# Attention values of two heads made in one product, with tokens standing in the array

## The chip, the cores and the metric

The kernel runs on one core of a Trainium2 chip. The metric is the device time of one execution in microseconds (us), as the median of several runs. TensorE (PE) multiplies, VectorE (DVE), ScalarE (ACT) and GpSimd (POOL) do the elementwise work, SyncE (SP) issues most transfers. Each engine takes its instructions strictly in the order in which they are written, and waits at semaphores.

## The reference, cut to what matters

```python
xn = layernorm(x)                                  # x: 2 x 512 x 512
q = rope((xn @ wq).reshape(B, S, 32, 128))
k = rope((xn @ wk).reshape(B, S, 8, 128))
v =      (xn @ wv).reshape(B, S, 8, 128)           # the values: the change is here
attn = softmax(mask(q k^T / sqrt(128)))            # causal, window of 128; 4 query heads share a key head
s = (attn v).reshape(B, S, 4096) @ wo
g = silu(ffn(xn))                                  # 512 -> 1792 -> 512, dequantised weights, gated
out = x + s * g
```

## The kernel before

**Arithmetic.** Every float32 operand of a product is split in a high and a low part (`hi`: ACT copies to the rounded type; `lo`: POOL or DVE subtracts). A product is then three passes on TensorE, `three_passes` (L36 to L40): high by low, low by high, high by high. In the profile nearly all products therefore stand on L38, L39 and L40, and are told apart by their operands.

**Order of the work.** A *unit* is one key head `g` (8 of them) and one batch row `b` (2), 16 units in all. A unit has four *tiles* `j` of 128 query tokens (64 tiles, numbered `n`). All five engines run through the same order of heads, written once in `over_heads`: head 0, a hardware loop over heads 1 to 6, head 7. In `body`, while the tiles of one unit go through softmax, TensorE makes the projections of the next unit ahead of time. A projection ("piece" `k`) is `project`: 12 matmuls of 512 columns with a 128 x 128 block of weights standing in the array and 512 transposed tokens (`xt_hi`, `xt_lo`) streaming past. Piece 0 is the key, 1 to 4 are the four query heads, 5 the value (`V_`). They use three PSUM banks in turn; `proj_drained` frees them.

**The value before.** With weights standing, the value comes out as head dimension by tokens. The attention product needs it the other way round, so DVE copies it to `v_t` (`drain_v`), TensorE turns it by four transposes of 128 x 128 (`turn_v`, L1079), ACT and DVE split the result (`hi_of_v` L1229, `lo_of_v` L1480).

**One tile on TensorE**, in order: `turn_probs` (four transposes of the normalised probabilities of tile n, L1099), in the last tile of a unit `turn_v` of the next unit, `scores` of tile n+1 (12 matmuls of 160 columns), a projection (`before`), `project_out` of tile n-1 (12 matmuls by `wo`), `weigh_values` of tile n (3 matmuls for the first tile of a unit, 6 for the others; operands `pt_hi`, `v_lo`), and a second projection (`after`) in tiles 0 and 1. Over the tiles 0 to 3 the pieces are (1, 2), (3, 4), 5, and the key of the unit after the next.

**What stands between scores and `turn_probs`.** For tile n+1: DVE `fold_and_max` (L1516, L1518, with L1524 more in the first tile of a unit, L1527), ACT `exps` (L1242, one per query head), DVE `invert` (L1532), ACT `normalise` (L1248, one per query head), each releasing one transpose. On DVE this stands behind `lo_of_o` of tile n-1 (L1544, waits for ACT's `hi_of_o`, which waits for `weigh_values`) and `unfold` of tile n (L1540). In the last tile `lo_of_v` stands between `fold_and_max` and `invert`:

```python
if ahead and j == QB - 1:
    lo_of_v(un, bn)
if more and not early:
    invert(n + 1)
```

The FFN follows; its first pieces already run within the last head. Its weights are prepared there by DVE (`dequantise`), ACT and POOL (L209).

Of the kernel before, what the change touches and what calls it, by code (L numbers as in the profile page):

```python
# [6 lines left out]
F32 = mybir.dt.float32  # L7
# [35 lines left out]
class Shared:  # L43
# [6 lines left out]
    def __init__(self, nc, ctx):  # L50
# [7 lines left out]
        self.w_hi = sb("w_hi", [P, 6, KT, P], F32R)  # L58
        self.w_lo = sb("w_lo", [P, 6, KT, P], F32R)
# [169 lines left out]
class Sums:  # L229
# [3 lines left out]

    STEPS = 10

    def __init__(self, nc, sh, sb):
        self.sh = sh

        self.t = sb("sum_t", [P, 4, 2, P])
        self.more = sb("sum_more", [P, 2, 2, P])  # L240
        self.hi = sb("sum_hi_part", [P, 4, 2, P], F32R)

    @staticmethod
    def column(g):
        return ((g + 3) & 3) * P
# [9 lines left out]
    def step(self, pool, g, k):  # L255


        x = lambda part, row, hf: self.tokens(part, g, row, hf)
        t1, t2, t3, t4 = (self.row(i) for i in range(4))
        first, second = self.more[:, 0, :, :], self.more[:, 1, :, :]  # L260
        to, a, b, op, needs = (
            (t1, x(0, 0, 1), x(0, 0, 0), ALU.subtract, None),
            (first, x(1, 0, 1), x(1, 0, 0), ALU.subtract, None),
            (t1, t1, first, ALU.add, 2),
            (t3, x(0, 1, 1), x(0, 0, 1), ALU.subtract, None),
            (second, x(1, 1, 1), x(1, 0, 1), ALU.subtract, None),
            (t3, t3, second, ALU.add, 5),
            (first, x(0, 1, 1), x(1, 1, 1), ALU.add, None),
            (t2, first, t1, ALU.subtract, 7),
            (second, x(0, 1, 0), x(1, 1, 0), ALU.add, None),  # L270
            (t4, second, t2, ALU.subtract, 9))[k]
        if needs is not None:
            pool.wait_ge(self.sh.sum_step, g * self.STEPS + (needs - self.STEPS))
        pool.tensor_tensor(to, a, b, op).then_inc(self.sh.sum_step, 1)
# [4 lines left out]
    def high(self, act, g, i):  # L279

        act.wait_ge(self.sh.sum_step, g * self.STEPS + ((6, 10)[i] - self.STEPS))
        act.activation(self.half(self.hi, i), self.half(self.t, i), ACT.Copy).then_inc(self.sh.sum_hi, 1)

    def low(self, pool, g, i):
        pool.wait_ge(self.sh.sum_hi, g * 2 + (i - 1))
        if i == 0:

            pool.wait_ge(self.sh.sum_step, g * self.STEPS + (8 - self.STEPS))
        pool.tensor_tensor(self.half(self.t, i).bitcast(F32R), self.half(self.t, i), self.half(self.hi, i).bitcast(F32),
                           ALU.subtract).then_inc(self.sh.sum_lo, 1)  # L290

    def store(self, eng, g):
        sh = self.sh
        eng.wait_ge(sh.sum_lo, g * 2)
        for dram, t in zip(sh.sums_dram, (self.hi, self.t)):
            part = t[:, :, :, :].rearrange("p a k c -> p (a k) c")
            part = part if t is self.t else part.bitcast(F32)
            eng.dma_start(dram[:, bass.ds(g, 1), :, :].rearrange("p g a c -> p (g a) c"), part).then_inc(sh.sums_out, 16)

    @staticmethod  # L300
    def load(eng, sh, which, part, rows):

        for c in range(512 // P):
            eng.dma_start(sh.sums_in_sbuf[which][:, :, c * P:(c + 1) * P],
                          sh.sums_dram[part][:, 1 + c, rows, :]).then_inc(sh.sums_in, 16)

    def stored(self, eng, g):

        eng.wait_ge(self.sh.sums_out, g * 32)


class Seven:
# [9 lines left out]
    def __init__(self, nc, sh, fw, sb, sem):  # L322
# [17 lines left out]
        self.t_lo = [sb("t_lo_first", [P, 2, 2, 512], F32R)]  # L340

        self.copies = sb("copies", [P, 3, 512])
        self.gate_row = sb("gate_row", [P, 512])
        self.t_lo.append(sb("t_lo_second", [P, 2, 2, 512], F32R))
        self.acc = sb("ffn_acc", [P, TT, HID])
        self.gate2 = sb("gate2", [P, 512])
# [172 lines left out]
    def add_gate2(self, dve, blk):  # L519
        dve.wait_ge(self.copied, 3 * blk + 3)  # L520
        wait(dve, self.seven_silu, 2 * blk - 1)
        dve.tensor_tensor(self.gate2[:, :], self.bank(self.C), self.copies[:, 2, :], ALU.add).then_inc(self.added, 1)
# [5 lines left out]
    def silu_gate2(self, act, blk):  # L528
        act.wait_ge(self.added, 3 * blk + 2)
        wait(act, self.seven_mid, 2 * blk)  # L530
        act.activation(self.sh.tables[:, 1, :], self.gate2[:, :], ACT.Silu).then_inc(self.seven_silu, 1)
# [17 lines left out]
def ffn_block(nc, sh, fw, x, out, sem):  # L549
# [5 lines left out]
    with ExitStack() as ctx:  # L555
# [85 lines left out]
        def high_parts(act):  # L641
# [51 lines left out]
            for t in range(TT - 1):  # L693
                act.wait_ge(acc_done, TT * (PAIRS - 1) + t + 1)
                wait(act, gated, t - 3)
                act.activation(gate_of(t), acc[:, t, :], ACT.Silu).then_inc(gate_done, 1)
            for i, half in enumerate(HALVES):
                act.wait_ge(acc_done, TT * PAIRS + i)
                wait(act, gated, TT - 4 + i)
                act.activation(gate_of(TT - 1 + i)[:, half], acc[:, TT - 1, half], ACT.Silu).then_inc(gate_done, 1)  # L700

        def low_parts(pool):
# [23 lines left out]
            for t in range(TT - 1):  # L726
# [3 lines left out]
                pool.tensor_tensor(res[:, t, :], acc[:, t, :], res[:, t, :], ALU.add).then_inc(joined, 1)  # L730

        def sums(dve):
            def accumulate(after, t):
                dve.wait_ge(down_ready, after * TT + (t + 1 - TT))
                if after == 1:
                    dve.tensor_copy(acc[:, t, :], ps_down[:, t % 4, :]).then_inc(acc_done, 1)
                else:
                    dve.tensor_tensor(acc[:, t, :], ps_down[:, t % 4, :], acc[:, t, :], ALU.add).then_inc(acc_done, 1)

            def gate(t):  # L740
                dve.wait_ge(gate_done, t + 1)
                dve.tensor_tensor(acc[:, t, :], gate_of(t), sh.y[:, t, :], ALU.mult).then_inc(gated, 1)
# [46 lines left out]
            for i, half in enumerate(HALVES):  # L789
                dve.wait_ge(down_ready, PAIRS * TT + i)  # L790
                dve.tensor_tensor(acc[:, t, half], ps_down[:, (t + i) % 4, half], acc[:, t, half], ALU.add).then_inc(acc_done, 1)
# [13 lines left out]
def attention_block(nc, sh, fw, x, wq, wk, wv, wo, cos_in, sin_in, shown_in, absent_in, keep_in, ident_in, sem):  # L805


    K_, Q_, V_, WO_ = 0, 1, 5, 6
    NPIECE = 10
# [9 lines left out]
    PROJ = 7  # L819

    SUMMED = 3
    TURN = 6
    with ExitStack() as ctx:
# [7 lines left out]
        v_t = sb("v_t", [P, SEQ])  # L831
        v_hi = sb("v_hi", [P, 2, QB, P], F32R)
        v_lo = sb("v_lo", [P, 2, QB, P], F32R)
# [17 lines left out]
        made_sums = Sums(nc, sh, sb)  # L851
# [48 lines left out]
        v_drained = sem("v_drained")  # L900
# [24 lines left out]
        def over_heads(eng, body):  # L925

            body(0, False)
            with eng.Fori(1, NKV - 1) as g:
                body(g, False)
            body(NKV - 1, True)  # L930
# [12 lines left out]
        def load_weight(eng, g, p):  # L943
            s = p % RING
            wait(eng, w_split, g * NPIECE + (p - RING + 1))
            if p >= WO_:
                src = wo[bass.ds(g * (GQ * P) + (p - WO_) * P, P), :]
                dst = raw[s][:, :]
            else:
                w, col = (wk, g * P) if p == K_ else (wv, g * P) if p == V_ else (wq, g * (GQ * P) + (p - Q_) * P)  # L950
                src = w[:, bass.ds(col, P)].rearrange("(k p) c -> p k c", p=P)
                dst = raw[s][:, :].rearrange("p (k c) -> p k c", k=KT)
            eng.dma_start(dst, src).then_inc(raw_in[s], 16)

# [13 lines left out]
        def split_target(g, p):  # L968
            if p < WO_:
                flat = lambda w: w[:, p, :, :].rearrange("p k c -> p (k c)")  # L970
                return flat(w_hi), flat(w_lo)
            half = (g & 1) * (GQ * HID)
            at = bass.ds(half + (p - WO_) * HID, HID)
            return wo_hi[:, at], wo_lo[:, at]

        def weight_hi(act, g, p):
            act.wait_ge(raw_in[p % RING], g * 32 + (p // RING + 1) * 16)
            act.activation(split_target(g, p)[0], raw[p % RING][:, :], ACT.Copy).then_inc(w_hi_done, 1)  # L978

        def weight_lo(pool, g, p):  # L980
            pool.wait_ge(w_hi_done, g * NPIECE + (p + 1))
            hi, lo = split_target(g, p)
            pool.tensor_tensor(lo, raw[p % RING][:, :], hi.bitcast(F32), ALU.subtract).then_inc(w_split, 1)  # L983
# [3 lines left out]
        SPLIT_AT = {(0, 0): (0,), (0, 1): (1,), (0, 2): (2,), (0, 3): (3, 4), (1, 0): (5,), (1, 1): (6,),  # L987
                    (1, 2): (7, 8), (1, 3): (9,)}
# [13 lines left out]
        def before(g, b, j):  # L1002
            return ((2, 4, 5) if first_unit(g, b) else (1, 3, 5))[j]

        def after(g, b, j):
            return ((3, None, None) if first_unit(g, b) else (2, 4, None))[j]

        def left(g, b, j):

            return ((1, 3, None) if first_unit(g, b) else (None, 2, 4))[j]  # L1010
# [5 lines left out]
        BANK = ((0, 1, 2, 0, 1, 2, 0), (1, 2, 0, 1, 2, 0, 1))  # L1016

        FREE = ((-1, 0, -2), (-2, -1, 0))
        bank = lambda b, k: ps_proj[:, BANK[b][k], :]
        GROUP = TT // 2  # L1020

        def moves(sp):
# [4 lines left out]
            for p in range(2):  # L1027
                load_weight(sp, 0, p)
# [6 lines left out]
            for p in range(2, NPIECE):  # L1035
                load_weight(sp, 0, p)

            def body(g, last):
                if not last:
                    for p in range(NPIECE):  # L1040
                        load_weight(sp, g + 1, p)
# [4 lines left out]
            sp.wait_ge(sh.sums_out, (NKV - 2) * 32)  # L1046

            sp.wait_ge(w_split, NKV * NPIECE)
# [14 lines left out]
        def products(pe):  # L1063
            def project(g, unit, b, k):
                wait(pe, w_split, g * NPIECE + (k + 1))
                wait(pe, proj_drained, unit * PROJ + (k - 2 if k >= 3 else FREE[b][k]))
                for t in range(KT):
                    cols = slice(b * SEQ, (b + 1) * SEQ)
                    last = three_passes(pe, bank(b, k), (w_hi[:, k, t, :], w_lo[:, k, t, :]),
                                        (xt_hi[:, t, cols], xt_lo[:, t, cols]), t == 0, t == KT - 1)  # L1070
                last.then_inc(proj_ready, 1)

            def turn_v(unit, b):
                if isinstance(unit, int) and unit == 0:
                    pe.wait_ge(v_drained, 1)
                else:
# [636 lines left out]
```

## Time and profile before

| | |
|---|---|
| median of 3 runs (lowest, highest) | 873.48 us (872.38, 873.61) |
| the profiled execution: its own time, its span | 873.48 us, 871.0 us |
| TensorE's mean granted clock | 0.999 |
| PE busy | 861.2 us, 99% of the span, 4340 matmuls |
| weight loads (PEld), beside the matmuls | 725.6 us, 83% |
| DVE, POOL, ACT busy | 674.5, 577.2, 493.5 us |

Times in the rows are microseconds from the span's start; the time of an execution is 2.5 us more than its span. Matmuls are pipelined: the duration of one (390 ns for 512 columns) covers its way through the array, and the next starts before it ends. What a matmul takes of the engine is the distance from its start to the next start.

### The profile page before, as it was taken

Reading aid. Unit: us, or ns where it says so; the run is one execution under the profiler, and the core shown is the slowest. Engines: PE = TensorE matmul, PEld = TensorE weight load, DVE = VectorE, ACT = ScalarE, POOL = GpSimd, SP = SyncE. Lnnn points to the kernel's source line nnn. Section 1 sums busy time; section 2 is a strip of 40 time slices with the busy share of each in tenths; the row PEclk is TensorE's granted clock in tenths of the full one; section 3 lists DMA queues with packets and bytes.
Section 4 is the critical chain, followed back from the end, with each engine's and each line's share of the span. In section 5 each row is a group of like instructions: output and inputs, shape, how many; then the busy total and the mean of one; then the engine's idle time right before and its main releaser. Section 6 shows DMA issues by size and latency. Waiting matters only on the chain.

```text
span 871.0 us, 14447 instructions
## 1 busy us (share of the span) xinstructions
PE 861.2 (99%) x4340; PEld 725.6 (83%) x4340; DVE 674.5 (77%) x1264; ACT 493.5 (57%) x1322; POOL 577.2 (66%) x500
## 2 busy tenths in 40 slices
PE   8999999999999999999999999999999999999997
PEld 7888888888888888888888888888888888888886
DVE  8877777877686877877776877778665888989876
ACT  5766565655656566656556555665564444444443
POOL 4665566666675776667666757764446887888865
PEclk9999999999999999999999999999999999999999
DMA  8111110131003012100311020116374564655542
GB/s 263 38 49 37 36 39 25 26 97 36 25 14 106 24 36 90 30 24 24 96 36 36 24 85 24 36 48 159 85 212 120 144 179 132 177 150 167 161 133 96
DMA packets 94851, 72.25 MB, mean 83 GB/s; under 512 B 4192, under 2 KB 80480, under 8 KB 94816
## 3 DMA queue, kind: packets, MB, share of 16 engines
q1 hardware_dynamic: 94096, 70.70, 27.6%
q10 hardware_dynamic: 720, 1.11, 0.4%
q8 instruction: 18, 0.29, 0.1%
q14 instruction: 17, 0.14, 0.1%
HBM read 63.41 MB, written 8.39 MB: 82 GB/s over the span
## 4 chain that ended last, share of the span: by engine, by line
PE 91%; DVE 5%; ACT 2%; DMA 1%; POOL 1%; issue 1%; SPq 0%; DVEq 0%
PE ps L38 29%; PE ps L39 29%; PE ps L40 29%; PE ps L1099 3%; PE ps L1079 1%; ACT probs L1242 1%; DMA work<-L_attn_wv 1%; DVE ps L1507 1%; DMA y<-L_attn_x 0%; DVE work L1503 0%; DVE work L1502 0%; DVE work L1509 0%; POOL w_lo L983 0%; POOL pt_lo L1373 0%; DVE xt_lo L1471 0%
## 5 line engine op out<-in xcount | busy, mean ns | idle before, releaser
L38 PE MATMUL ps<-xt_hi,w_lo 128*128 128x512 f32 x412 | 164.5, 399 | 0.4 <-POOL w_lo L209 0.4
L39 PE MATMUL ps<-xt_lo,w_hi 128*128 128x512 f32 x412 | 161.5, 392 | 0.0
L40 PE MATMUL ps<-xt_hi,w_hi 128*128 128x512 f32 x412 | 160.7, 390 | 0.0
L1373 POOL TENSOR_TENSOR pt_lo<-kept,pt_hi 128x512 fp32r<-128x512 f32 x112 | 142.8, 1293 | 24.9 <-ACT pt_hi L1253 24.6
L1368 POOL TENSOR_TENSOR q_lo<-work,q_hi 128x512 fp32r<-128x512 f32 x63 | 81.3, 1292 | 90.9 <-ACT q_hi L1225 90.9
L1242 ACT ACTIVATE probs<-ps,neg_max 128x128 f32<-128x128 f32 x256 | 90.7, 366 | 42.8 <-DVE neg_max L1527 42.8
L1253 ACT ACTIVATE pt_hi<-kept 128x512 fp32r<-128x512 f32 x112 | 69.2, 633 | 65.6 <-DVE kept L1540 65.6
L38 PE MATMUL ps<-wo_hi,o_lo 128*128 (+1 forms) x256 | 99.8, 390 | 0.1
L40 PE MATMUL ps<-wo_hi,o_hi 128*128 (+1 forms) x256 | 99.6, 389 | 0.0
L39 PE MATMUL ps<-wo_lo,o_hi 128*128 (+1 forms) x256 | 99.6, 389 | 0.0
L40 PEld LDWEIGHTS ps<-xt_hi,w_hi 128*128 128x128 f32 x412 | 77.5, 188 | 17.4
L1248 ACT ACTIVATE probs<-probs,inv 128x128 f32<-128x128 f32 x256 | 81.6, 390 | 17.8 <-DVE inv L1532 17.8
L38 PEld LDWEIGHTS ps<-xt_hi,w_lo 128*128 128x128 f32 x412 | 77.6, 188 | 15.4 <-POOL w_lo L209 0.7
L39 PEld LDWEIGHTS ps<-xt_lo,w_hi 128*128 128x128 f32 x412 | 77.6, 188 | 13.9
L1225 ACT ACTIVATE q_hi<-work 128x512 fp32r<-128x512 f32 x64 | 40.5, 633 | 80.7 <-DVE work L1509 79.8
L1540 DVE TENSOR_TENSOR kept<-ps,keep_sb 128x512 f32<-128x512 f32 x112 | 72.6, 684 | 15.7 <-PE ps L1099 15.6
L1544 DVE TENSOR_TENSOR o_lo<-ps,o_hi 128x512 fp32r<-128x512 f32 x64 | 44.3, 692 | 50.2 <-ACT o_hi L1257 50.2
L983 POOL TENSOR_TENSOR w_lo<-work,w_hi 128x512 fp32r<-128x512 f32 x48 | 61.5, 1289 | 26.8 <-ACT w_hi L978 16.7
L38 PE MATMUL ps<-k_hi,q_lo 128*128 128x160 f32 x256 | 73.5, 287 | 0.7 <-DVE xt_lo L1471 0.7
L39 PE MATMUL ps<-k_lo,q_hi 128*128 128x160 f32 x256 | 70.3, 275 | 0.0
L40 PE MATMUL ps<-k_hi,q_hi 128*128 128x160 f32 x256 | 70.2, 274 | 0.0
L1368 POOL TENSOR_TENSOR k_lo<-work,k_hi 128x512 fp32r<-128x512 f32 x16 | 20.8, 1298 | 63.0 <-ACT k_hi L1225 63.0
(174 smaller groups left out, 2234.7 us busy)
## 6 DMA issues: line engine op xcount, KB each, us to landing
work<-L_attn_wq SPq DMA_DIRECT2D x32, 256.0 KB, 2.8
work<-L_attn_wo SPq DMA_DIRECT2D x32, 256.0 KB, 2.7
work<-L_ffn_gate_w SPq DMA_DIRECT2D x14, 256.0 KB, 3.7
work<-L_ffn_gate_z SPq DMA_DIRECT2D x14, 256.0 KB, 4.6
work<-L_ffn_gate_s SPq DMA_DIRECT2D x14, 256.0 KB, 5.8
work<-L_ffn_up_w SPq DMA_DIRECT2D x14, 256.0 KB, 2.9
work<-L_ffn_up_z SPq DMA_DIRECT2D x14, 256.0 KB, 4.0
work<-L_ffn_up_s SPq DMA_DIRECT2D x14, 256.0 KB, 4.5
```

What stands on the lines that cost most here:

```text
L38: pe.matmul(out, stat[1], mov[0], start=first, stop=False, skip_group_check=grown)
L39: pe.matmul(out, stat[0], mov[1], start=False, stop=False, skip_group_check=grown)
L40: return pe.matmul(out, stat[0], mov[0], start=False, stop=last, skip_group_check=grown)
L983: pool.tensor_tensor(lo, raw[p % RING][:, :], hi.bitcast(F32), ALU.subtract).then_inc(w_split, 1)
L1225: act.activation(rope_target(b, i)[0], by_group(row_of(unit, b, i), i), ACT.Copy).then_inc(rope_hi, 1)
L1242: act.activation(in_halves(probs[:, h, :], h), by_key(folded_scores(h), h), ACT.Exp, bias=neg_max[:, h:h + 1], accum_out=total[:, h:h + 1] ...
L1248: act.activation(probs[:, h, :], probs[:, h, :], ACT.Copy, scale=inv[:, h:h + 1]).then_inc(probs_ready, 1)
L1253: act.activation(pt_hi[:, w, :], kept[:, w, :], ACT.Copy).then_inc(pt_hi_done, 1)
L1368: pool.tensor_tensor(lo, by_group(row_of(unit, b, i), i), hi.bitcast(F32), ALU.subtract).then_inc(rope_split, 1)
L1373: pool.tensor_tensor(pt_lo[:, w, :], kept[:, w, :], pt_hi[:, w, :].bitcast(F32), ALU.subtract).then_inc(pt_split, 1)
L1540: dve.tensor_tensor(grouped(kept[:, w, :]), grouped(ps_pt), seen, ALU.mult).then_inc(kept_done, 1)
L1544: dve.tensor_tensor(o_by_group(o_lo), ps_o.rearrange("p (g h c) -> p g h c", g=NG, h=GQ), o_by_group(o_hi).bitcast(F32), ALU.subtract).the ...
```

## The change

The values of two heads `g` (even) and `g + 1` are made together, with 128 tokens standing and the weights of both heads streaming (256 columns), so that they come out tokens by head dimension. There is no `v_t`, no `drain_v`, no `turn_v`. Each batch row of a pair of heads has two pieces, 5 and 6, of 24 matmuls each. They are made only ahead of units of even heads (`par` 0); units of odd heads have pieces 0 to 4 alone. So a body whose next unit has values makes pieces (1, 2), (3, 4), (5, 6), key over its tiles, and one whose next unit has none makes (1, 2), (3, 4), key, nothing. Bodies of the first sort are (even head, b 0) and (odd head, b 1).

```diff
+        def uses(g, par, b):
+            return g * 12 + ((0, 7), (2, 7))[par][b]
@@ project
+                if k >= V_:
+                    for t in range(2):
+                        tile = slice(b * SEQ + (2 * (k - V_) + t) * P, b * SEQ + (2 * (k - V_) + t + 1) * P)
+                        for c in ks:
+                            last = three_passes(pe, out[:, t * 2 * P:(t + 1) * 2 * P], (xt_hi[:, c, tile], xt_lo[:, c, tile]),
+                                                [values_weights(w)[:, c, :] for w in (w_hi, w_lo)], c == 0, c == KT - 1)
@@ which piece stands where
+        def with_values(par, b):
+            return par == b
+        def before(g, par, b, j):
+            if first_unit(g, b):
+                return (2, 4, 5)[j]
+            return (1, 3, 5)[j] if with_values(par, b) else (1, 3, None)[j]
+        def after(g, par, b, j):
+            if first_unit(g, b):
+                return (3, None, 6)[j]
+            return (2, 4, 6)[j] if with_values(par, b) else (2, 4, None)[j]
@@ TensorE's body
-                        if ahead and j == QB - 1:
-                            turn_v(un, bn)
...
-                        if ahead and j < QB - 1:
-                            project(gn, un, bn, before(g, b, j))
-                        elif not last:
-                            project(g + 1, unit + 2, b, 0)
+                        if ahead and j < QB - 1 and before(g, par, b, j):
+                            project(gn, pn, bn, before(g, par, b, j))
+                        elif not last and j == (QB - 1 if with_values(par, b) else QB - 2):
+                            project(g + 1, 1 - par, b, 0)
@@ DVE's body (ACT's hi_of_v moves likewise)
-                        if ahead and j == QB - 1:
-                            lo_of_v(un, bn)
+                        if ahead and j == QB - 1 and with_values(par, b):
+                            lo_of_v(gn, bn, 1)
                         if more and not early:
                             invert(n + 1)
...
-                        if ahead and j == 2:
-                            drain_v(un, bn)
+                        if ahead and j == 2 and with_values(par, b):
+                            lo_of_v(gn, bn, 0)
@@ when the weights of the next head are split (before: one table with 10 pieces)
+        SPLIT_AT = (
+            {(0, 0): (0,), (0, 1): (1, 2), (0, 2): (3,), (0, 3): (4, 5), (1, 0): (6,), (1, 1): (7, 8), (1, 2): (9,), (1, 3): (10,)},
+            {(0, 0): (0,), (0, 1): (1,), (0, 2): (2,), (0, 3): (3, 4), (1, 1): (5,), (1, 2): (6, 7), (1, 3): (8,)})
@@ the order of heads
+            for g in range(2):
+                body(g, g, False)
+            with eng.Fori(1, NKV // 2 - 1) as pair:
+                body(pair * 2, 0, False)
+                body(pair * 2 + 1, 1, False)
+            body(NKV - 2, 0, False)
+            body(NKV - 1, 1, True)
```

Beside this, 11 weight pieces are split for an even head and 9 for an odd one (10 each before). `Sums`, work for the FFN that POOL and ACT do between the tiles, runs in the four heads of the loop (six before), with operands formed in another order, in rows of `work` that were free. The FFN's sums lie in two tensors instead of one, and one of its operations writes in place instead of to a row of its own.

## Rows read from the trace of the kernel before

**Rows 1.** The page: busy time by engine, a group of weight loads.

```profile
PE 861.2 (99%) x4340; PEld 725.6 (83%) x4340; DVE 674.5 (77%) x1264; ACT 493.5 (57%) x1322; POOL 577.2 (66%) x500
...
L40 PEld LDWEIGHTS ps<-xt_hi,w_hi 128*128 128x128 f32 x412 | 77.5, 188 | 17.4
```

**Rows 2.** What TensorE waited for: us in total, times, longest.

```profile
PE ps L1167 <- DVE q_hi L1560: 1.5, 1, 1.5
...
PE ps L38 <- DVE xt_lo L1471: 0.7, 1, 0.7
```

**Rows 3.** Timeline of TensorE, tile 3 of head 3, b 0, into tile 0.

```profile
302.63 0.60 PE L1099 MATMUL ps<-ident_sb,probs 128*128 128x128 f32 x4
...
303.42 0.32 PE L38 MATMUL ps<-k_hi,q_lo 128*128 128x160 f32 x1
...
304.80 0.43 PE L38 MATMUL ps<-xt_hi,w_lo 128*128 128x512 f32 x1
...
307.60 0.39 PE L38 MATMUL ps<-wo_hi,o_lo 128*128 x1
...
310.32 0.39 PE L38 MATMUL ps<-pt_hi,v_lo 128*128 128x512 f32 x1
...
311.69 0.60 PE L1099 MATMUL ps<-ident_sb,probs 128*128 128x128 f32 x4
312.04 0.32 PE L38 MATMUL ps<-k_hi,q_lo 128*128 128x160 f32 x1
...
318.97 0.41 PE L38 MATMUL ps<-pt_hi,v_lo 128*128 128x512 f32 x1
```

**Rows 4.** Timeline of TensorE, the end: matmuls of 256 columns.

```profile
863.70 0.28 PE L38 MATMUL ps<-w_hi,mid_lo 128*128 128x256 f32 x1
...
864.41 0.28 PE L38 MATMUL ps<-w_hi,mid_lo 128*128 128x256 f32 x1
```

**Rows 5.** Timeline of DVE, the same tile 3.

```profile
303.45 0.69 DVE L1544 TENSOR_TENSOR o_lo<-ps,o_hi 128x512 fp32r<-128x512 f32 x1 [1.30 <-ACT o_hi L1257]
304.06 1.28 DVE L1540 TENSOR_TENSOR kept<-ps,keep_sb 128x512 f32<-128x512 f32 x2
...
309.28 0.69 DVE L1480 TENSOR_TENSOR v_lo<-ps,v_hi 128x512 fp32r<-128x512 f32 x1 [2.07 <-ACT v_hi L1229]
309.88 0.17 DVE L1532 RECIPROCAL inv<-total 128x4 f32<-128x4 f32 x1
```

**Rows 6.** Timeline of ACT, the same tile.

```profile
307.25 0.37 ACT L1242 ACTIVATE probs<-ps,neg_max 128x128 f32<-128x128 f32 x1 [1.24 <-DVE neg_max L1527]
```

**Rows 7.** Timeline of POOL, tile 0 behind it.

```profile
317.45 1.31 POOL L1373 TENSOR_TENSOR pt_lo<-kept,pt_hi 128x512 fp32r<-128x512 f32 x1
```

**Rows 8.** Timeline of ACT, last head.

```profile
618.37 1.27 ACT L1248 ACTIVATE probs<-probs,inv 128x128 f32<-128x128 f32 x4
...
629.24 1.28 ACT L1248 ACTIVATE probs<-probs,inv 128x128 f32<-128x128 f32 x4 [0.84 <-DVE inv L1532]
...
634.08 0.37 ACT L1242 ACTIVATE probs<-ps,neg_max 128x128 f32<-128x128 f32 x1 [0.44 <-DVE neg_max L1527]
...
635.84 1.28 ACT L1248 ACTIVATE probs<-probs,inv 128x128 f32<-128x128 f32 x4 [0.25 <-DVE inv L1532]
```

**Rows 9.** Timeline of TensorE, last head, b 0: scores of three tiles, one late turn.

```profile
612.16 0.32 PE L38 MATMUL ps<-k_hi,q_lo 128*128 128x160 f32 x1
...
621.24 0.32 PE L38 MATMUL ps<-k_hi,q_lo 128*128 128x160 f32 x1
...
629.70 1.20 PE L1099 MATMUL ps<-ident_sb,probs 128*128 128x128 f32 x4
...
630.67 0.31 PE L38 MATMUL ps<-k_hi,q_lo 128*128 128x160 f32 x1
```

**Rows 10.** Timeline of TensorE, the start: first value, first scores.

```profile
27.40 0.48 PE L38 MATMUL ps<-xt_hi,w_lo 128*128 128x512 f32 x1
...
31.05 0.31 PE L38 MATMUL ps<-k_hi,q_lo 128*128 128x160 f32 x1 [0.68 <-DVE xt_lo L1471]
```

More of the change, by code:

```diff
@@ L850, in attention_block @@
         keep = sb("keep_sb", [P, 2, P])
-        made_sums = Sums(nc, sh, sb)
+        made_sums = Sums(sh)
         neg_max = sb("neg_max", [P, GQ])
@@ L1000, in row_of, with left, roped_beside @@
             return roped_first[i % 4] if isinstance(unit, int) and unit == 0 else roped[:, (5 * b + i) % 2, :]
[L1002 to L1010, printed above, removed]
+        def with_values(par, b):
[8 more added lines that the diff above has]
+            return (2, 4, 6)[j] if with_values(par, b) else (2, 4, None)[j]
+        def left(g, par, b, j):
+            if first_unit(g, b):
+                return (1, 3, None)[j]
+            return (None, 2, 4)[j]
+        def roped_beside(g, par, b, j):
+            i = before(g, par, b, j) if j < QB - 1 else None
+            return i if i is not None and i < V_ else None
         def first_unit(g, b):
             return isinstance(g, int) and (g, b) == (0, 0)
-        BANK = ((0, 1, 2, 0, 1, 2, 0), (1, 2, 0, 1, 2, 0, 1))
-        FREE = ((-1, 0, -2), (-2, -1, 0))
-        bank = lambda b, k: ps_proj[:, BANK[b][k], :]
+        bank = lambda par, b, k: ps_proj[:, (uses(0, par, b) + k) % 3, :]
+        values = lambda at: at.rearrange("p (t h c) -> p t h c", t=2, h=2)
         GROUP = TT // 2
@@ L1063, in products, with project @@
         def products(pe):
[L1064 to L1067, printed above, removed]
-                    cols = slice(b * SEQ, (b + 1) * SEQ)
[L1069 to L1076, printed above, removed]
-                    pe.wait_ge(proj_drained, unit * PROJ + TURN)
-                for t in range(QB):
-                    last = pe.transpose(bank(b, TURN)[:, t * P:(t + 1) * P], v_t[:, t * P:(t + 1) * P], ident[:, :])
-                last.then_inc(proj_ready, 1)
+            def project(g, par, b, k, ks=range(KT)):
+                if ks[0] == 0:
+                    wait(pe, w_split, pieces(g, par) + (k + 1 if k < V_ else V_ + 2))
+                    wait(pe, proj_drained, uses(g, par, b) + (k - 2))
+                out = bank(par, b, k)
+                if k >= V_:
[4 more added lines that the diff above has]
+                                                [values_weights(w)[:, c, :] for w in (w_hi, w_lo)], c == 0, c == KT - 1)
+                else:
+                    cols = slice(b * SEQ, (b + 1) * SEQ)
+                    for t in ks:
+                        last = three_passes(pe, out, (w_hi[:, k, t, :], w_lo[:, k, t, :]),
+                                            (xt_hi[:, t, cols], xt_lo[:, t, cols]), t == 0, t == KT - 1)
+                if ks[-1] == KT - 1:
+                    last.then_inc(proj_ready, 1)
             def scores(n, unit, b, j):
@@ L1170, in products @@
             project_first()
-            for k in range(1, TURN):
+            for k in range(1, V_ + 2):
                 if k == V_:
@@ L1177, in products, with body @@
             scores(0, 0, 0, 0)
-            turn_v(0, 0)
             pe.wait_ge(xt_done, TT)
-            project(0, 1, 1, 0)
-            project(0, 1, 1, 1)
-            def body(g, last):
+            project(0, 0, 1, 0)
+            project(0, 0, 1, 1)
+            def body(g, par, last):
                 for b in range(2):
@@ L1337, in body @@
                         behind = first_unit(g, b) and j == 1
-                        if ahead and j < 2 and not behind:
-                            hi_of_roped(un, bn, before(g, b, j))
+                        if ahead and roped_beside(g, par, b, j) and not behind:
+                            hi_of_roped(gn, pn, bn, before(g, par, b, j))
+                        if ahead and j == 2 and with_values(par, b):
+                            hi_of_v(gn, bn, 0)
                         if not last and j == QB - 1:
-                            hi_of_roped(unit + 2, b, 0)
+                            hi_of_roped(g + 1, 1 - par, b, 0)
                         if last:
@@ L1393, in low_parts, with body @@
             pool.memset(y[:, TT - 1, :], 0.0).then_inc(y_zeroed, 1)
-            for p in range(WO_, WO_ + 2):
-                weight_lo(pool, 0, p)
-            def body(g, last):
+            for p in range(WO_[0], WO_[0] + 2):
+                weight_lo(pool, 0, 0, p)
+            def body(g, par, last):
                 for b in range(2):
@@ L1472, in lo_of_x, with lo_of_v @@
                                       xt_hi[:, :, t * P:(t + 1) * P].bitcast(F32), ALU.subtract).then_inc(xt_done, 1)
-            def drain_v(unit, b):
-                dve.wait_ge(proj_ready, unit * PROJ + (V_ + 1))
-                dve.tensor_copy(v_t[:, :], bank(b, V_)).then_inc(proj_drained, 1)
-            def lo_of_v(unit, b):
-                dve.wait_ge(v_hi_done, unit + 1)
-                dve.tensor_tensor(v_lo[:, b, :, :], bank(b, TURN).rearrange("p (t c) -> p t c", t=QB),
-                                  v_hi[:, b, :, :].bitcast(F32),
-                                  ALU.subtract).then_inc(proj_drained, 2 if isinstance(unit, int) and unit == 0 else 1)
+            def lo_of_v(g, b, part):
+                dve.wait_ge(v_hi_done, g * 2 + (2 * b + part + 1))
+                dve.tensor_tensor(v_lo[:, b, 2 * part:2 * part + 2, :, :], values(bank(0, b, V_ + part)),
+                                  v_hi[:, b, 2 * part:2 * part + 2, :, :].bitcast(F32), ALU.subtract).then_inc(proj_drained, 1)
             def rope_first(i):
-                half, at = P // 2, bank(0, i)
+                half, at = P // 2, bank(0, 0, i)
                 dve.wait_ge(proj_ready, i + 1)
@@ L1581, in sums, with body @@
             lo_of_x(1, range(2, GROUP))
+            lo_of_v(0, 0, 0)
+            lo_of_v(0, 0, 1)
             fold_and_max(0, 0, 0)
-            lo_of_v(0, 0)
             invert(0)
-            rope(1, 1, 0)
-            def body(g, last):
+            rope(0, 0, 1, 0)
+            def body(g, par, last):
                 for b in range(2):
```

323 lines of the change are left out of this document (164 added, 159 removed).

## Prediction, before the change was run

> **What bounds the kernel now.** I read the page first: PE is busy for 861.2 us of 871.0 [rows 1]. Next the table of what PE waited for: it has six entries of one wait each, the largest 1.5 us at the very start, the next that matters here 0.7 us before the first scores [rows 2]. So TensorE sets the end, and two things count: how long each matmul holds it, and whether the other engines still deliver in time if it has less to do. For the first I take distances from start to start in the timeline, since durations overlap. For the second I follow one passage from the last tile of a unit to the first tile of the next through DVE, ACT and POOL [rows 3, 5 to 7].
>
> **The products.** A projection of 12 matmuls of 512 columns holds PE from 304.80 to 307.60, 2.80 us [rows 3]. The four transposes of a value: from `turn_probs` to scores 302.63 to 303.42 is 0.79 us with them, 311.69 to 312.04 is 0.35 us without [rows 3], so `turn_v` costs 0.44 us. The new matmuls have 256 columns. Before has twelve such, in the kernel's last product: six steps from 863.70 to 864.41, 0.118 us each [rows 4]. Bounds: the 160-column scores go at (304.80 - 303.42) / 12 = 0.115 us with their start-up [rows 3]; upwards I allow the 0.006 us a matmul by which a projection in the attention (2.80 / 12 = 0.233) is slower than an output product there ((310.32 - 307.60) / 12 = 0.227), so 0.124. I take 0.118, the same shape.
> Over the kernel 16 value projections go (16 x 2.80 = 44.8 us), 384 matmuls of 256 columns come (384 x 0.118 = 45.3; 44.2 to 47.6), and 16 turns go (7.0). With PE busy throughout that is 6.5 us less.
>
> A weight load lasts 188 ns in the rows [rows 1], but in the rows of 256 columns a load and a matmul come every 118 ns [rows 4], so loads overlap. The Trainium skill, "Perfetto Trace Analysis", section "Identifying the Most-Contended Engine", says that matmul busy time is a bad measure of TensorE, and that the busy share of LDWEIGHTS should be used. By that rule the change goes the wrong way: the loads are 83% busy already and 128 more come (192 for the products less 64 of the turns). If they bound at their duration, 384 x 0.188 us would make the sum 27 us worse; the spacing in the rows contradicts it.
>
> **What each passage costs.** A body whose next unit has values ("with") holds 48 x 0.118 = 5.68 us of values in tile 2 where it had 2.80, and has no turn: +2.44 us. Its last tile still has the key to cover softmax, and with piece 6 behind `weigh_values` DVE finishes `lo_of_o` before the turn, so I expect no wait there. There are seven such bodies that are not the start: heads 0, 2, 4, 6 with b 0 and 1, 3, 5 with b 1. 7 x 2.44 = +17.1.
>
> A body whose next unit has none ("without") loses the value's 2.80 us and the turn's 0.44. Tile 2 gets the key in the value's place and keeps its length. Tile 3 is left with turn 0.35, scores 1.38, `project_out` 2.72, `weigh_values` 1.37 (311.69 - 310.32): 5.82 us from turn to turn [rows 3]. What must happen in it elsewhere? From the turn at 302.63, DVE does `lo_of_o` at 303.45, which waits for the preceding tile's output, `unfold` from 304.06 for 1.28 us, then the folds and maxima; ACT starts the exponentials at 307.25, 4.62 us after the turn [rows 5, 6]. None of this waited for scores, which end at 304.80 plus their way through the array, nor for the turn of the value: it stands in the order of DVE, and stays. From the exponentials on the value's split goes (`v_lo` after 2.07 us of waiting, 309.28, [rows 5]); the last head's second unit shows the rest without it: exponentials 634.08, `normalise` 635.84, 1.76 us [rows 8]. And the one late turn of before shows the end: `normalise` 629.24, turn 629.70, 0.46 us, then scores 630.67, 0.97 us behind the turn and not 0.35, because each transpose waits for its head [rows 8, 9]. So the turn can start 4.62 + 1.76 + 0.46 = 6.84 us after the last, and scores at 7.81. PE would be there after 5.82 and have scores at 6.17. That is a wait of 1.64 us in each passage; the cover that hid it was the key's 2.80 us. The tile from turn to next scores was 312.04 - 302.63 = 9.41 [rows 3], and becomes 7.81: -1.60 and not -3.24. Seven such bodies (heads 0, 2, 4, 6 with b 1; 1, 3, 5 with b 0): 7 x -1.60 = -11.2.
>
> What is late next: in tile 0 behind it, POOL's `pt_lo` stands behind `lo` of the key and two weight pieces. It ended at 317.45 + 1.31 = 318.76, 8.88 us after `invert` (309.88), and PE used it at 318.97, without slack to speak of [rows 3, 5, 7]. Now `invert` is 0.68 us before the turn (0.46 from `normalise` to the turn, the 0.17 that `invert` takes, and 0.05 to pass it on, an estimate), not 1.81 (311.69 - 309.88), so `pt_lo` ends 6.16 + 8.88 = 15.04 after the old turn; PE is at `weigh_values` at 7.81 + (318.97 - 312.04) = 14.74. With the semaphore some 0.4 us of waiting, in the three bodies of heads 1, 3, 5 with b 0, where tile 3 splits two pieces; the others split one and escape: +1.1 (0 to 2.8 if all seven wait).
>
> **The last head, b 0,** has nothing in tiles 2 and 3. From scores of tile 2 (612.16) to the scores behind tile 3 (630.67) it takes 18.51 us [rows 9]. Scores of tile 3 then depend on `normalise`, which stands behind a query's rotation: 618.37 + 0.46 + 0.97 = 619.80 in place of 621.24 [rows 8, 9], -1.44 of 3.24. In tile 3 the late turn (0.97 less 0.35) goes, since `lo_of_v` leaves its chain, and the FFN's first product may wait a little for its weight: about -0.4, estimated. Together -1.8.
>
> **The start.** From the first value to scores is 31.05 - 27.40 = 3.65 us, 0.68 of it waiting [rows 10]. Two pieces take 5.68 and cover that wait: +2.0; the turn goes: +1.6.
>
> Costed at nothing: `drain_v`'s 16 copies leave DVE (77% busy), which had time. The weight pieces are the same in number and are loaded five ahead. Fewer `Sums` steps free POOL where PE does not wait. The FFN's new addresses change no instruction's shape. The longer loop body: tiles in the loop and outside it have equal lengths in before.
>
> **Sum:** +17.1 - 11.2 + 1.1 - 1.8 + 1.6 = +6.8 us. The profiled execution took 873.48 us, which is also the median, so 880.3 us. With the bounds of the pace (-1.2, +2.3), the wait in `weigh_values` (-1.1, +1.7) and the last head (1 either way) the likeliest case runs from 877 to 884.
>
> **Rivals.**
> (a) *The wait is not there*: ACT and DVE catch up in tile 3 because they have less to do, and the whole saving stays. The sum without any wait: +17.1 - 7 x 3.24 - 3.9 (last head, its old wait gone too) + 1.6 = -7.9, so 865.6 us, faster. For it: PE's table of waits is nearly empty now. Against it: 4.62 us of the chain is DVE's order behind the preceding tile, which the change does not touch. It decides from a wait of under 7.9 / 8 = 1.0 us a passage.
> (b) *A wait of half the size or a little more*, if DVE's folds come forward since nothing else of the value stands in ACT's and DVE's queues: at 0.8 to 1.2 us in eight passages the sum is -1.5 to +1.7, so 872 to 875 us. For it: the first exponential was not critical before and may have had slack on the way, though `unfold`, folds and maxima stand close behind each other [rows 5, 6].
> (c) *More waits*: 0.124 us a matmul and a late `pt_lo` everywhere, also a weight piece that comes late where two are split at one tile: 884 to 888.
> (d) *Loads bind* (the rule above): 384 x (0.188 - 0.118) = +27 us more, about 907.
>
> **Chances.** My forecast 0.73; (a) 0.09; (b) 0.11, of it 0.04 faster, 0.05 the same, 0.02 slower; (c) 0.06; (d) 0.01. A measurement of this kernel tells a change of about 0.2% (1.7 us) from none. Faster 0.13, same 0.05, slower 0.82. The range 873 to 885 leaves out (a), most of the faster part of (b), half of (c), and (d): under 0.2.
>
> **What would show it.** Turns of `probs` that last 1.20 us in place of 0.60 behind every body without values, perhaps with a wait for ACT's `normalise` in PE's table; 7.8 us from the turn of tile 3 to the scores behind the next. The matmuls of 256 columns every 0.118 us, the transposes of `v_t` gone. Tiles 2 of bodies with values about 2.9 us longer. The first scores at about 33.1. I am wrong if turns in those passages come under 6.5 us after the last (then (a) or (b)), or if the new matmuls go slower than 0.124 us, or if PE waits in a body with values.

## The result, and the profile after

The changed kernel takes 881.64 us, the median of 4 runs (880.88 to 882.42), against 873.53 (872.38 to 873.61) for the kernel before on the same chip: 0.9% slower, ratio 1.010 (95% interval 1.0088 to 1.0113). The forecast was 880.3, with a range of 873 to 885. The profiled execution took 882.42 us, its span 880.6, so 9.6 us more than before (871.0). Its time is 1.8 us more than its span, where before it was 2.5 us, for a reason that no row shows: the times of the two profiled executions differ by 8.9 us.

The page's first part, engine by engine:

```profile
PE 865.5 (98%) x4468; PEld 730.6 (83%) x4468; DVE 665.9 (76%) x1249; ACT 490.5 (56%) x1317; POOL 557.7 (63%) x476
```

What PE waited for (us in total, times, longest):

```profile
PE ps L38 <- POOL pt_lo L1417: 4.3, 11, 0.6
PE ps L1139 <- ACT probs L1291: 2.1, 4, 1.0
PE ps L1209 <- DVE q_hi L1601: 1.5, 1, 1.5
```

Before, PE's table held six single waits [rows 2]. Now two repeated ones lead it: `turn_probs` (L1139) for `normalise`, and `weigh_values` for POOL's `pt_lo`. The prediction named both, but `pt_lo` for another place: it expected that wait in tile 0 behind the bodies of heads 1, 3 and 5 with b 0, and eight of the eleven listed here stand in tile 3 of the even heads (see below). They add up to 6.4 us, which is not what the passages lost: a turn that starts on time but gets its four heads one after the other is busy, not waiting. So the tile lengths must be read, from turn to turn.

Timeline of PE after, tile 3 of head 3, b 0, into tile 0 and on to its `weigh_values` (start, length), the place of [rows 3]:

```profile
307.87 0.60 PE L1139 MATMUL ps<-ident_sb,probs 128*128 128x128 f32 x4
...
308.23 0.32 PE L38 MATMUL ps<-k_hi,q_lo 128*128 128x160 f32 x1
...
309.61 0.44 PE L38 MATMUL ps<-wo_hi,o_lo 128*128 128x512 f32 x1
...
312.43 0.39 PE L38 MATMUL ps<-pt_hi,v_lo 128*128 128x512 f32 x1
...
314.69 1.20 PE L1139 MATMUL ps<-ident_sb,probs 128*128 128x128 f32 x4 [0.40 <-ACT probs L1291]
315.77 0.31 PE L38 MATMUL ps<-k_hi,q_lo 128*128 128x160 f32 x1
...
322.97 0.50 PE L38 MATMUL ps<-pt_hi,v_lo 128*128 128x512 f32 x1
```

Timeline of ACT after, the same tile, the place of [rows 6]:

```profile
312.49 0.37 ACT L1285 ACTIVATE probs<-ps,neg_max 128x128 f32<-128x128 f32 x1 [1.23 <-DVE neg_max L1568]
...
314.24 1.28 ACT L1291 ACTIVATE probs<-probs,inv 128x128 f32<-128x128 f32 x4 [0.24 <-DVE inv L1573]
```

From the turn at 307.87 the exponentials start after 4.62 us, `normalise` after 6.37, the next turn after 6.82, and scores after 7.90. The prediction had 4.62, 6.38, 6.84 and 7.81. The turn lasts 1.20 us and not 0.60, as expected, since it follows `normalise` head by head.

Timelines of PE after, the matmuls of 256 columns at the start and the first scores, the place of [rows 10]:

```profile
27.59 0.36 PE L38 MATMUL ps<-w_hi,xt_lo 128*128 128x256 f32 x1
...
33.42 0.24 PE L38 MATMUL ps<-k_hi,q_lo 128*128 128x160 f32 x1
```

That is 5.83 us where it was 3.65 [rows 10]; the first turn of values, which followed, is gone, and up to the first turn of `probs` 1.9 us are lost.

**The account.** Each passage is the distance between turns of `probs`, here and before, both from profiled executions:

| place | forecast, us | measured, us |
|---|---|---|
| start, to the first turn | +1.6 | +1.9 |
| seven bodies with values | +17.1 | +17.5 |
| seven bodies without, with the tile behind each | -11.2 + 1.1 | -6.3 (four even heads) - 3.4 (three odd) = -9.7 |
| last head, b 0 | -1.8 | -1.1 |
| jump of the loop, before head 4 | 0 | +0.9 |
| sum | +6.8 | +9.5 of the span's +9.6 |

The rest of the kernel keeps its length: from the last turn to the end it takes 218.9 us in both.

Of the four timed runs two show a mean granted clock of 0.996 (882.42 and 882.32) and two 0.998 and 0.999 (880.88 and 880.97). The profiled one has a stretch at half clock, in the last head (that row above). In the two runs at the higher mean clock the change costs some 7.4 us, and the forecast is out by 0.6. In the rows no term came out below its forecast, and together they are 2.7 us above it; that the time lies nearer is in part luck, since 0.7 us of it is the smaller distance between time and span.

### The profile page after: what moved, and what is told of

Same layout as the page of the kernel before. It is cut to its first block, busy times and chain, and to the rows that moved or that the text cites. A ratio compares the mean times of both kernels' runs of the same rounds, so it can differ in the third digit from the quotient of the medians.

```text
span 880.6 us, 13957 instructions
## 1 busy us (share of the span) xinstructions
PE 865.5 (98%) x4468; PEld 730.6 (83%) x4468; DVE 665.9 (76%) x1249; ACT 490.5 (56%) x1317; POOL 557.7 (63%) x476
## 4 chain that ended last, share of the span: by engine, by line
PE 58%; POOL 19%; issue 16%; DVE 4%; ACT 2%; POOLq 0%; DVEq 0%; ACTq 0%
PE ps L38 18%; PE ps L39 18%; PE ps L40 18%; POOL pt_lo L1417 6%; POOL q_lo L1412 4%; POOL work L272 3%; POOL w_lo L1007 2%; POOL wo_lo L1007 2%; PE ps L1139 2%; POOL k_lo L1412 1%; PE ps L1209 1%; POOL work L287 1%; ACT probs L1285 1%; DVE ps L1548 1%; DVE kept L1581 1%
## 5 line engine op out<-in xcount | busy, mean ns | idle before, releaser
L38 PE MATMUL ps<-xt_hi,w_lo 128*128 128x512 f32 x348 | 138.2, 397 | 0.0
L39 PE MATMUL ps<-xt_lo,w_hi 128*128 128x512 f32 x348 | 136.1, 391 | 0.0
L40 PE MATMUL ps<-xt_hi,w_hi 128*128 128x512 f32 x348 | 135.7, 390 | 0.0
L38 PE MATMUL ps<-wo_hi,o_lo 128*128 128x512 f32 x256 | 101.1, 395 | 0.1
L39 PE MATMUL ps<-wo_lo,o_hi 128*128 128x512 f32 x256 | 100.5, 393 | 0.0
L40 PE MATMUL ps<-wo_hi,o_hi 128*128 128x512 f32 x256 | 100.1, 391 | 0.0
L40 PEld LDWEIGHTS ps<-xt_hi,w_hi 128*128 128x128 f32 x348 | 65.4, 188 | 14.4
L38 PEld LDWEIGHTS ps<-xt_hi,w_lo 128*128 128x128 f32 x348 | 65.5, 188 | 12.3
L39 PEld LDWEIGHTS ps<-xt_lo,w_hi 128*128 128x128 f32 x348 | 65.5, 188 | 11.9
```

Source lines behind the costliest of these rows:

```text
L38: pe.matmul(out, stat[1], mov[0], start=first, stop=False, skip_group_check=grown)
L39: pe.matmul(out, stat[0], mov[1], start=False, stop=False, skip_group_check=grown)
L40: return pe.matmul(out, stat[0], mov[0], start=False, stop=last, skip_group_check=grown)
```

## The experiments

Theory C is the prediction's: a tile without a projection holds too little work for PE to cover softmax's chain through DVE and ACT, so the saved work comes back as waiting. Rival P: the matmuls of 256 columns, with twice the weight loads, cost it. Rival O: the longer loop body does.

**1. The key back in the last tile.** Tile 2 of a body without values is now the empty one; the values stay as in the change.

```
- elif not last and j == (QB - 1 if with_values(par, b) else QB - 2):
+ elif not last and j == QB - 1:
      project(g + 1, 1 - par, b, 0)
```

> In bodies without values the key goes back to the last tile, and tile 2 has no projection. Theory C (cover): the loss of the change is the wait at turn_probs in a tile with too little of TensorE's work behind scores. Then the wait only moves, from tile 3 to tile 2, where the rotation of query 4 stands before the inverse: turn to turn 7.0 us there as in the last head of after, scores 0.6 us late, tile 3 some 9.2 us, and tile 0 behind it near the 10.7 us of before. Sum for the three tiles 26.9 in place of 26.7 (even head) and 27.3 (odd head), so 878 to 883. Rival P (products): the 384 matmuls of 256 columns and their doubled weight loads cost the time; then 881.6 too, but tile 2 without projection takes 5.8 us and tile 3 8.6.

Measured: 885.69 us (884.73 to 886.5), 1.0138 (1.0121 to 1.0155). The wait moved into tile 2, with the size expected: 7.00 us from turn to turn. The time was expected at 878 to 883, so the size was missed. PE around the late turn, and the granted clock in that stretch (windows: us, busy time and instructions of PE, PEld, DVE, ACT, POOL, then PEclk, DMA share, GB/s):

```profile
300.91 0.60 PE L1139 MATMUL ps<-ident_sb,probs 128*128 128x128 f32 x4
...
307.91 1.21 PE L1139 MATMUL ps<-ident_sb,probs 128*128 128x128 f32 x4 [0.92 <-ACT probs L1290]
...
310.80 0.71 PE L38 MATMUL ps<-xt_hi,w_lo 128*128 128x512 f32 x1
...
312.16 0.63 PE L38 MATMUL ps<-xt_hi,w_lo 128*128 128x512 f32 x1
```

```profile
308.00:310.00 2.00, 2.00 (x13) 1.48 (x13) 0.75 (x2) 1.74 (x5) 1.10 (x2) 0.98 0.00 0
310.00:312.00 2.00, 2.00 (x8) 1.81 (x8) 1.97 (x7) 1.23 (x2) 1.82 (x2) 0.50 0.03 8
312.00:314.00 2.00, 2.00 (x7) 1.56 (x7) 0.97 (x3) 0.96 (x6) 2.00 (x3) 0.66 0.36 131
314.00:316.00 2.00, 2.00 (x11) 1.62 (x10) 1.04 (x3) 1.75 (x9) 1.24 (x2) 1.00 0.00 0
```

Behind a wait of 0.92 us and transposes that come spread over 1.21 us, the granted clock falls to 0.50, the 1.2 GHz of the two levels, and matmuls of 512 columns come 0.45 us apart (310.80 to 312.16, three steps) and not 0.23. The profile has this behind three of the seven such turns: the tile behind, which holds the key, is there 10.98 to 11.00 us long, 1.9 us longer than before. Behind the other four, after the same wait, it is 9.34 to 9.44, near the 9.2 expected. Three times 1.6 us is 4.8 us; without it the profiled execution, 886.39 us, would come to some 881.6 us (an estimate), inside the expectation. All four runs have a mean granted clock of 0.994 to 0.996. So a wait of this sort can be followed by a second cost, in the clock; why it is so behind three and not behind four, these runs don't show.

**2. The key in two halves.** Two of its six steps in tile 2, four in tile 3, so that no tile is empty.

```
- elif not last and j == (QB - 1 if with_values(par, b) else QB - 2):
+ elif not last and with_values(par, b) and j == QB - 1:
      project(g + 1, 1 - par, b, 0)
+ elif not last and not with_values(par, b) and j >= QB - 2:
+     project(g + 1, 1 - par, b, 0, range(2) if j == QB - 2 else range(2, KT))
```

> In bodies without values the key's product is cut in two: six matmuls in tile 2, six in tile 3. Nothing else changes, TensorE's work is the same to the matmul. Theory C: both tiles then have 5.82 + 1.40 = 7.2 us of work against a chain of 7.0 and 6.8, so no wait of size is left; 13 us of waits in seven passages go, 867 to 871, which is below before. Rival P: 881 to 882, unchanged. Rival O (the longer loop body and its instruction fetch cost it): unchanged too.

Measured: 873.63 us (873.46 to 874.52, 10 runs), 1.0005 (0.9995 to 1.0014). The products are those of the changed kernel, matmul for matmul; only the place of part of the key differs, and 8.0 us are back. That speaks for C and against P and O as the main cause. But 867 to 871 was expected, so 3 to 7 us are missing. PE in head 2, b 1, tiles 2 and 3:

```profile
258.59 0.60 PE L1139 MATMUL ps<-ident_sb,probs 128*128 128x128 f32 x4
...
265.84 0.96 PE L1139 MATMUL ps<-ident_sb,probs 128*128 128x128 f32 x4
...
273.60 0.60 PE L1139 MATMUL ps<-ident_sb,probs 128*128 128x128 f32 x4
```

The turn of 265.84 still lasts 0.96 us: the chain of tile 2 has not quite caught up. The two tiles save 1.39 and 1.30 us on before, where PE's work alone would save 1.40 and 1.84: some 0.55 us in each of seven passages, 3.9 us in all. Experiments 5 to 7 look for more of it, one place each.

**3. The key early everywhere.** In bodies with values too the key goes into tile 2, so that their tile 3 is empty as well.

```
- elif not last and j == (QB - 1 if with_values(par, b) else QB - 2):
+ elif not last and not with_values(par, b) and j == QB - 2:
      project(g + 1, 1 - par, b, 0)
  ...                                        # behind the second projection (`after`):
+ if not last and with_values(par, b) and j == QB - 2:
+     project(g + 1, 1 - par, b, 0)
```

> The suspected cost is doubled: in bodies with values the key goes to tile 2 as well, behind piece 6, so that every last tile is without a projection. Theory C: in seven more passages tile 2 gains 2.8 us and tile 3 falls not by 2.8 but from 8.6 to 7.8 (its chain holds the value's split too), and scores come 0.6 us late: about +2.6 us each, 896 to 902. Rivals P and O: 881 to 882.

Measured: 902.37 us (899.23 to 903.31), 1.032 (1.0296 to 1.0345), just above the 896 to 902 expected. The same products in another order cost another 20.7 us. PE's waits, now in the bodies with values too:

```profile
PE ps L1139 <- ACT probs L1292: 11.4, 11, 2.4
...
PE ps L38 <- POOL pt_lo L1418: 4.1, 11, 0.6
```

Against before a passage with values has some +5.75 us in tile 2, -1.85 in tile 3 (only -0.56 ahead of the loop's jump), and +0.6 to +1.2 in the tile behind, or +2.2 to +3.5 in the three tiles where the granted clock fell to 0.50 again.

**4. Five matmuls more in the empty tile.** Their result is read by nobody; the output stays the same.

```
+ elif not last and not with_values(par, b) and j == QB - 1:
+     pe.wait_ge(proj_drained, uses(g + 1, 1 - par, b) - 1)
+     for _i in range(5):
+         pe.matmul(bank(1 - par, b, 1), xt_hi[:, 0, 0:P], xt_hi[:, 0, 0:SEQ], ...)
```

> Five matmuls of 512 columns that nobody reads are added between scores and project_out in tile 3 of the seven bodies without values, 5 x 0.227 = 1.14 us each, 7.9 us of TensorE's time in all. Theory C: they run inside the wait of 1.5 us and cost nothing, 880 to 883. Rival P, TensorE without spare time: 889 to 890.

Measured: 881.33 us (881.04 to 882.24), 1.009 (1.0073 to 1.0107): the time of the changed kernel. The tile of head 3, b 0, for comparison with the one shown above:

```profile
307.60 0.60 PE L1139 MATMUL ps<-ident_sb,probs 128*128 128x128 f32 x4
...
309.34 1.37 PE L1244 MATMUL ps<-xt_hi 128*128 128x512 f32 x5
...
314.66 0.97 PE L1139 MATMUL ps<-ident_sb,probs 128*128 128x128 f32 x4
315.50 0.31 PE L38 MATMUL ps<-k_hi,q_lo 128*128 128x160 f32 x1
```

From turn to scores it is 7.90 us, as without them (315.77 - 307.87): the turn starts 0.24 us later and is that much shorter. Five matmuls of 0.227 us in seven tiles, 7.9 us of work, cost nothing: the end of this tile is set by the chain through DVE and ACT (in the even heads by POOL as well, see below). This is the plainest evidence for C.

**5 to 8. What experiment 2 still lacked.** Each of 5 to 7 adds one edit to experiment 2, and 8 has all three. In 5, seven unread matmuls stand in tile 2 of the last head, b 0, which has no projection of its own. In 6 the heads are unrolled. In 7 the two-piece splits are moved, so that POOL's `pt_lo` has no second piece ahead of it in the odd passages.

```
  # 5
+ if last and b == 0 and j == QB - 2:
+     pe.wait_ge(proj_drained, uses(g, par, 1) + 4)
+     for _i in range(7):
+         pe.matmul(bank(par, 1, 0), xt_hi[:, 0, 0:P], xt_hi[:, 0, 0:SEQ], ...)
  # 6, in place of the four heads written out and the loop over two pairs
+ for g in range(NKV):
+     body(g, g % 2, g == NKV - 1)
  # 7, in SPLIT_AT[0]
- (0, 3): (4, 5), (1, 0): (6,), (1, 1): (7, 8), (1, 2): (9,), (1, 3): (10,)
+ (0, 3): (4,), (1, 0): (5,), (1, 1): (6, 7), (1, 2): (8, 9), (1, 3): (10,)
```

> On the key cut in halves: in tile 2 of the last head's first unit, where TensorE waits 1 us and its transposes come one by one, seven matmuls that nobody reads are added (1.6 us). In after and with the halves the granted clock was at half for some 3.5 us in the tile behind that wait, in those runs whose mean clock is 0.996. If the wait brings the clock down, the fall is gone, the tile behind is 1.7 us shorter, and the spread between runs with it: 872.0 in place of 873.6. If it has another cause (a dequantisation, transfers), 873.6 to 874.2.

> On the key cut in halves: the eight heads are written out, there is no loop. In after, once, at the start of head 4, where the loop jumps back, DVE sits 2.35 us without a cause in the profile, and a tile is 0.9 us longer. If the jump is the cause, that goes: 872.7 in place of 873.6. If code is what costs, more code makes it slower, 874 or more.

> On the key cut in halves: for even heads only one weight piece is split in tile 3 of b 0, the later ones move on. POOL then starts the low part of the probabilities of the next tile 0 some 1.3 us sooner, and the wait of TensorE for it behind bodies of odd heads (0.4 us each, three of them) goes: 872.4 in place of 873.6. If those waits have another cause: 873.6.

> The halves with all three edits of e5, e6 and e7: if each of them does what it is expected to do, 1.6 + 0.9 + 1.2 us less than the halves alone, 869.9, below the kernel before. If only the clock counts, 872.

Measured, 11 runs each beside 33 of the kernel before (872.8 us):

| | us | ratio (interval) |
|---|---|---|
| 5 | 873.85 (873.52 to 874.85) | 1.001 (1.0001 to 1.0019) |
| 6 | 872.97 (872.76 to 874.15) | 1.0002 (0.9993 to 1.0011) |
| 7 | 872.4 (872.02 to 873.7) | 0.9998 (0.9989 to 1.0007) |
| 8 | 871.57 (871.42 to 871.87) | 0.9986 (0.9977 to 0.9995) |

6 takes 0.7 us off experiment 2 (expected 0.9) and 7 takes 1.2 off (expected 1.2). Experiment 2 was timed on another chip, beside 13 runs of before at 873.13 us; the spans, of which before has a median of 870.7 on both chips, say the same: 871.8 in 2, 871.9 in 5, 871.2 in 6, 870.6 in 7, 869.8 in 8. 5 was expected to take 1.6 off and takes nothing: next to 6 and 7, tile 2 of the last head is 0.5 us longer and tile 3 as much shorter. 8 was expected at 869.9; it comes out at the sum of 6 and 7 (873.63 - 0.66 - 1.23 = 871.74). It is the only version whose interval lies below 1: it beats the kernel before by 1.2 us, 0.14%, less than the 0.2% that the prediction took as the least change to be told from none.

POOL in 7, tile 0 behind head 3, b 0, and in the changed kernel at the same place:

```profile
314.40 1.29 POOL L1007 TENSOR_TENSOR w_lo<-work,w_hi 128x512 fp32r<-128x512 f32 x1
315.65 1.30 POOL L1418 TENSOR_TENSOR pt_lo<-kept,pt_hi 128x512 fp32r<-128x512 f32 x1
```

```profile
319.13 2.53 POOL L1007 TENSOR_TENSOR w_lo<-work,w_hi 128x512 fp32r<-128x512 f32 x2
321.63 1.28 POOL L1417 TENSOR_TENSOR pt_lo<-kept,pt_hi 128x512 fp32r<-128x512 f32 x1
```

One piece ahead of `pt_lo` and not two, and the 0.4 us of each odd passage are gone. The page and PE's waits of 8:

```profile
PE 860.9 (99%) x4475; PEld 731.5 (84%) x4475; DVE 665.9 (77%) x1249; ACT 490.1 (56%) x1317; POOL 557.8 (64%) x476
```

```profile
PE ps L38 <- POOL pt_lo L1417: 0.2, 1, 0.2
```

The wait for `probs` no longer stands in the table, and the one for `pt_lo` is down from 4.3 us in 11 to 0.2 in one.

## Why the prediction was right, point by point

**The wait in bodies without values** was the deciding step, and it held to 0.1 us where it was worked out (head 3, b 0: 6.82 us from turn to turn, forecast 6.84). Experiment 4 shows that PE's work doesn't set this tile's length, experiments 1 and 3 that the loss goes where the empty tile goes, experiment 2 that it mostly goes away when no tile is empty. Rivals (a), no wait, and (b), half of it, needed turns under 6.5 us after the last; there are none in these passages.

**The even heads** came close for another reason in part. There PE meets `pt_lo` of tile 3 first. PE and POOL after, head 2, b 1, tile 3, then POOL before at the same place:

```profile
269.67 0.60 PE L1139 MATMUL ps<-ident_sb,probs 128*128 128x128 f32 x4
...
274.91 0.50 PE L38 MATMUL ps<-pt_hi,v_lo 128*128 128x512 f32 x1 [0.51 <-POOL pt_lo L1417]
...
276.15 0.50 PE L38 MATMUL ps<-pt_hi,v_lo 128*128 128x512 f32 x1 [0.28 <-POOL pt_lo L1417]
...
276.94 0.75 PE L1139 MATMUL ps<-ident_sb,probs 128*128 128x128 f32 x4
```

```profile
271.06 2.55 POOL L1007 TENSOR_TENSOR wo_lo<-work,wo_hi 128x512 fp32r<-128x512 f32 x2 [1.97 <-ACT wo_hi L1002]
...
273.58 2.52 POOL L1417 TENSOR_TENSOR pt_lo<-kept,pt_hi 128x512 fp32r<-128x512 f32 x2
```

```profile
264.42 2.55 POOL L983 TENSOR_TENSOR wo_lo<-work,wo_hi 128x512 f32 x2 [2.13 <-ACT wo_hi L978]
```

`pt_lo` of both halves stands behind two pieces of the output weight. They stood there before too, where the key's product covered them. The turn is then 7.27 us after the last, and lasts 0.75 us: two late things of nearly one size, of which the prediction had only the second. It looked for a late `pt_lo` in tile 0 alone, where the even passages "split one and escape", and not in tile 3 itself; that step was incomplete, and cost nothing by luck: the tile is 1.78 us shorter than before, and the one behind it 0.14 to 0.28 longer, -1.5 to -1.6 together where -1.60 was forecast. In the odd ones the late `pt_lo` of tile 0 came as said: that tile is 1.1 us longer, and 0.62 for scores behind a late turn and 0.4 for `pt_lo` were forecast.

**The products.** 384 matmuls go every 0.120 us (46.3 us; forecast 0.118, 45.3), and a passage with values costs 2.50 us on average (forecast 2.44). Rival (d) would need 0.188. The Trainium skill ("Perfetto Trace Analysis", "Identifying the Most-Contended Engine") would judge TensorE's headroom by its share of the peak arithmetic and by the busy share of its weight loads, and not by how long its matmuls are busy. Here the share of the loads is 83% at 873.5 us, 83% at 881.6 and 84% in the fastest version at 871.6, so it doesn't order these kernels; the distance between starts and the turn-to-turn lengths do.

**Mis-sized: the last head,** -1.1 and not -1.8. Its first wait came as forecast (scores behind tile 2 stand 1.3 us sooner, forecast 1.44), but PE then works at half clock for some 3.4 us. PE and windows after:

```profile
629.62 1.21 PE L1139 MATMUL ps<-ident_sb,probs 128*128 128x128 f32 x4 [0.96 <-ACT probs L1291]
...
632.17 0.71 PE L38 MATMUL ps<-wo_hi,o_lo 128*128 128x512 f32 x1
...
633.53 0.63 PE L38 MATMUL ps<-wo_hi,o_lo 128*128 128x512 f32 x1
```

```profile
628.00:632.00 4.00, 3.04 (x18) 2.02 (x18) 2.32 (x5) 2.28 (x6) 1.27 (x1) 1.00 0.01 2
632.00:636.00 4.00, 4.00 (x13) 3.25 (x13) 3.90 (x11) 1.83 (x3) 2.28 (x2) 0.57 0.43 113
636.00:640.00 4.00, 4.00 (x20) 3.29 (x19) 2.10 (x5) 3.42 (x13) 1.64 (x3) 1.00 0.36 87
```

Output products come 0.45 us apart (632.17 to 633.53, three steps), not 0.227, and PE loses about 1.6 us there. In profiles without the fall (experiments 6 and 7) the three tiles around it give -2.2 in sum, so 1.1 of the loss reaches the end, and the forecast without it was near.

**Costed at nothing, and not nothing: the loop.** Where the loop jumps back, before head 4, DVE stands idle for 2.35 us for no reason that the profile shows, between `lo_of_o` and `unfold`. DVE after, then at the same place before and in experiment 6, and PE after:

```profile
360.31 0.69 DVE L1585 TENSOR_TENSOR o_lo<-ps,o_hi 128x512 fp32r<-128x512 f32 x1 [0.59 <-ACT o_hi L1300]
363.35 0.69 DVE L1581 TENSOR_TENSOR kept<-ps,keep_sb 128x512 f32<-128x512 f32 x1 [2.35 <-issue]
```

```profile
353.90 0.69 DVE L1544 TENSOR_TENSOR o_lo<-ps,o_hi 128x512 fp32r<-128x512 f32 x1 [0.58 <-ACT o_hi L1257]
354.51 0.68 DVE L1540 TENSOR_TENSOR kept<-ps,keep_sb 128x512 f32<-128x512 f32 x1
```

```profile
355.93 0.69 DVE L1581 TENSOR_TENSOR o_lo<-ps,o_hi 128x512 fp32r<-128x512 f32 x1 [0.59 <-ACT o_hi L1296]
356.53 0.68 DVE L1577 TENSOR_TENSOR kept<-ps,keep_sb 128x512 f32<-128x512 f32 x1
```

```profile
366.12 0.50 PE L38 MATMUL ps<-pt_hi,v_lo 128*128 128x512 f32 x1 [0.58 <-POOL pt_lo L1417]
```

The late `unfold` makes `pt_hi` and `pt_lo` late, and PE waits for `pt_lo`; the tile takes 11.56 us where it took 10.68, in a passage with values. Before, `unfold` follows `lo_of_o` at once behind each of the loop's five jumps. Unrolled (experiment 6) the idle time is gone and the tile takes 10.65 us. So "tiles in the loop and outside it have equal lengths in before" was true and no proof: it held for a loop body of one head, and the change makes a body of two. Rival O is right for this 0.9 us. What the jump does in those 2.35 us, and why the shorter body has nothing like it, was not tried.

**What stays open.** What brings the clock down. In the profiles of the change and of experiments 1 to 4, 6 and 7 a turn waits 0.9 us or more for `probs` 21 times; within the attention the granted clock falls behind nine of these turns and nowhere else. Whether seven filler matmuls keep the clock up is open too: a mean clock of 0.996 or 0.997 shows in 5 of 32 runs of experiments 2, 6 and 7 and in none of 22 with the filler (5 and 8), but the medians don't move, so it is suggested and not shown.

## What to carry to other kernels

Before you move work out of a tile because its engine is the busy one, write down what that work hid: the chain through the other engines has a length of its own (here 6.8 us from turn to turn), and the tile ends no sooner than that. Work saved in one tile is worth its time only if what remains can be spread so that each tile still covers the chain; split a block into parts before you move it whole. A tile that loses its cover must be read again for everything that the cover hid, POOL's order among them, and a loop whose body becomes longer for what stands behind its jump.

## What the runs showed of the hardware

The granted clock fell to its lower level for some 3.4 us behind a PE wait of only about 1 us, with four transposes spread over 1.2 us and 160-column scores between: once in the profile of the changed kernel and three times in that of experiment 1, where such turns stand in more passages, but not behind each of them. The two runs of the changed kernel with a mean clock of 0.996 take 1.4 us more than the other two. That the wait is the cause is suggested by the place of the falls and not shown; the prediction had no term for it.

A loop whose body was made twice as long had 2.35 us of idle VectorE behind its jump back, which the shorter loop did not have and which unrolling took away.
